# Routing six of eight token tiles beside the last attention tile

### What does this kernel compute?

```python
x = x + _L1_attn_ref(_layernorm(x, axis=-1), ...)
x = x + _L1_ffn_ref(_layernorm(x, axis=-1), ...)

def _L1_ffn_ref(x, w12, w3, gate_w):       # 8 experts, H = 512
    scores = jnp.einsum('btd,ed->bte', x, gate_w)
    topk_scores, topk_idx = jax.lax.top_k(scores, 2)
    topk_probs = jax.nn.softmax(topk_scores, axis=-1)
    ...
    h12 = jnp.einsum('btd,ehd->bteh', x, w12)
    h1, h2 = (h12[..., :H], h12[..., H:])
    hidden = jax.nn.silu(h1) * h2
    expert_out = jnp.einsum('bteh,edh->bted', hidden, w3)
    return jnp.sum(total_probs[..., None] * expert_out, axis=-2)
```

### Which lines change?

Tiles 0 to 5 form a first group, tiles 6 and 7 a second. The first group's inverse deviations are taken when tile 6 is through; its norm stands ahead of VectorE's work of attention tile 7, and its transposes, copies and logits are placed between the steps of tile 7 on TensorE and ScalarE. VectorE's choice of experts and slots for it stands behind tile 7's output and ahead of the last sum and result. GpSimd scatters tile 0 ahead of the second group's inverse deviations, then tiles 1 to 5, then 6 and 7. The second group repeats all steps with two tiles. The loads of the blocks still wait for all 16 scatters. The scattered rows, the turned tokens and the small PSUM areas have new places. The core of the diff:

```diff
+EARLY6 = TILES - 2
+GROUPS6 = ((0, EARLY6), (EARLY6, TILES))
...
-        stage6 = take(TOPK, TILES, ROW)
+        late6 = take(TOPK, TILES - EARLY6, ROW)
         y6 = [take(D) for _ in range(2)]
...
+        take = carve(region3[:, 0:3328])
+        early6 = take(TOPK, EARLY6, ROW)
+        stages6 = (early6, late6)
...
+        xTr6 = [v[:, :, :, :].rearrange("p c j q -> p c (j q)") for v in (xnT, qT)]
...
+        turned6 = (psC[:, 0:D], psS[:, 1536:1536 + D])
+        logits6 = psS[:, 1024:1024 + TILES * E1]
+        placed6 = (psS[:, 0:EARLY6 * E1], psS[:, 512:512 + (TILES - EARLY6) * E1])
+        counted6 = psS[:, 512 + (TILES - EARLY6) * E1:512 + (TILES - EARLY6 + 1) * E1]
...
+            def roots6(k, g):
+                r = slice(*GROUPS6[g])
+                pool.wait_ge(sem("var"), k + 1)
+                pool.tensor_tensor(rstd6[:, r], ve6[:, r], mhalf[:].broadcast_to((P, r.stop - r.start)), ALU.pow
+                                   ).then_inc(sem("rstd"), 1)
+
+            def scatter(t, g):
+                pool.wait_ge(sem("m6_slot"), g + 1)
+                pool.wait_ge(sem("m6_copied"), t + 1)
+                pool.wait_ge(sem("m6_gate"), g + 1)
+                for k in range(TOPK):
+                    n = k * TILES + t
+                    pool.indirect_dma_start(out=slots, out_offset=bass.IndirectOffsetOnAxis(ap=islot6[:, n:n + 1], axis=0),
+                                            in_=staged6(k, t), in_offset=None).then_inc(sem("m6_slotted"), 16)
...
+                if t == EARLY6:
+                    roots6(next(k), 0)
             root(next(k))
-
-            pool.wait_ge(sem("var"), N6 + TILES + 1)
-            pool.tensor_tensor(rstd6, ve6, mhalf[:].broadcast_to((P, TILES)), ALU.pow).then_inc(sem("rstd"), 1)
             pool.wait_ge(sem("m6_const"), 32)
...
+            scatter(0, 0)
+            roots6(next(k), 1)
+            for t in range(1, TILES):
+                scatter(t, 0 if t < EARLY6 else 1)
...
+            def token_turned(t):
+                act.wait_ge(sem("xnT_ps"), N6 + t + 1)
+                if t >= 2:
+                    act.wait_ge(sem("m6_routed_ps"), t - 1 if t <= EARLY6 else t)
+                act.activation(xTr6[t % 2], turned6[t % 2].rearrange("p (c q) -> p c q", c=KC), ACT.Copy
+                               ).then_inc(sem("xnT"), 1)
+
+            def token_copied(t):
+                act.wait_ge(sem("xn"), N6 + t + 1)
+                act.activation(staged6(1, t)[:, 0:D], staged6(0, t)[:, 0:D], ACT.Copy).then_inc(sem("m6_copied"), 1)
+
+            def ratio(g):
+                r = slice(*GROUPS6[g])
+                act.wait_ge(sem("m6_gap"), g + 1)
+                act.activation(gap6[:, r], gap6[:, r], ACT.Exp).then_inc(sem("m6_ratio"), 1)
...
             def tile(t):
                 if t + 2 < TILES:
                     turned_norm(t + 2)
+                if t == TILES - 1:
+                    token_turned(0)
+                    token_turned(1)
                 act.wait_ge(sem("a5_s"), t + 1)
                 act.activation(work5["s"], work5["s"], ACT.Exp, scale=SC_REL).then_inc(sem("a5_p"), 1)
+                if t == TILES - 1:
+                    token_turned(2)
                 attn_turned(work5, "a5", t, (psA, psB))
+                if t == TILES - 1:
+                    for n in range(3, EARLY6):
+                        token_turned(n)
                 if t + 2 < TILES:
                     biased(t + 2)
                 if t + 1 < TILES:
...
-            for t in range(TILES):
...
+            for t in range(EARLY6):
+                token_copied(t)
+            ratio(0)
+            for t in range(EARLY6, TILES):
+                token_turned(t)
+            for t in range(EARLY6, TILES):
+                token_copied(t)
+            ratio(1)
...
             def tile(t, w=work5):
+                if t == TILES - 1:
+                    tokens_normed(0, early)
                 dve.wait_ge(sem("a5_scores"), t + 1)
...
+            def tokens_normed(g, k):
+                r = slice(*GROUPS6[g])
+                dve.wait_ge(sem("m6_const"), 16)
+                ch(dve.tensor_copy(stages6[g][:, :, :, D], bc(ids6[:, r], 1, TOPK)))
+                dve.wait_ge(sem("rstd"), k + 1)
+                for t in range(*GROUPS6[g]):
+                    ts(staged6(0, t)[:, 0:D], xt(t), mv6[:, t, 0:1], rstd6[:, t:t + 1], ALU.subtract, ALU.mult
+                       ).then_inc(sem("xn"), 1)
...
+            def route(g):
+                a, b = GROUPS6[g]
+                n, r = b - a, slice(a, b)
...
+                dve.wait_ge(sem("m6_routed_ps"), b + g)
+                ch(dve.tensor_copy(logit, logits6[:, a * E1:b * E1].rearrange("p (t e) -> p t e", e=E1)))
+                other, own = bc(logit, 2, E1), bc(logit, 3, E1)
+                ch(tt(gt, other, own, ALU.is_gt))
...
+                tt(gap, top[:, 1], top[:, 0], ALU.subtract).then_inc(sem("m6_gap"), 1)
+                dve.wait_ge(sem("m6_ratio"), g + 1)
+                ch(ts(lead, gap, 1.0, None, ALU.add))
+                ch(dve.reciprocal(lead, lead))
+                ch(dve.tensor_copy(stages6[g][:, 0, :, D + 1], lead))
+                tt(stages6[g][:, 1, :, D + 1], gap, lead, ALU.mult).then_inc(sem("m6_gate"), 1)
+                dve.wait_ge(sem("m6_routed_ps"), b + g + 1)
+                ch(tt(place, placed6[g].rearrange("p (t e) -> p t e", e=E1), bc(base6, 1, n), ALU.add))
+                ch(tt(prod, pick, bc(place, 1, TOPK), ALU.mult))
+                ch(dve.tensor_reduce(slot, prod, AX.X, ALU.add))
+                dve.tensor_copy(islot6[:].rearrange("p (k t) -> p k t", k=TOPK)[:, :, r], slot).then_inc(sem("m6_slot"), 1)
...
             for t in range(TILES):
                 tile(t)
+                if t == EARLY6:
+                    early = spreads6(0)
+            route(0)
             result(TILES - 1, sum5(TILES - 1))
             dve.wait_ge(sem("a5_done"), TILES)
             ch.restart()
 
 
             spread6(TILES - 1)
...
+            tokens_normed(1, spreads6(1))
+            route(1)
...
                 corners(t)
                 if t + 1 < TILES:
                     values(t + 1)
+                if t == TILES - 1:
+                    pe.wait_ge(sem("a5_vbd"), TILES)
+                    token_turned(0)
+                    token_turned(1)
                 if t:
                     result(t - 1)
                 if t + 2 < TILES:
                 if t + 1 < TILES:
                     pe.wait_ge(sem("a5_s"), t + 1)
                     content(t + 1)
+                if t == TILES - 1:
+                    for n in range(2):
+                        logits(n)
+                        token_turned(n + 2)
                 if t:
                     pe.wait_ge(sem("a5_on"), t)
                     pe.wait_ge(sem("a5_oT"), t)
                 attn_turned(work5, "a5", t, (psA, psB))
+                if t == TILES - 1:
+                    for n in range(2, EARLY6 - 2):
+                        logits(n)
+                        token_turned(n + 2)
                 if t + 2 < TILES:
                     pe.wait_ge(sem("a5_eV"), t + 2)
                     projected(t + 2)
                 attn_weighted(work5, "a5", t, psA)
+                if t == TILES - 1:
+                    for n in range(EARLY6 - 2, EARLY6):
+                        logits(n)
                 if t + 2 < TILES:
                     positions(t + 2)
                 attn_turned_out("a5", t, psB)
...
+            def token_turned(t):
+                pe.wait_ge(sem("xn"), N6 + t + 1)
+                if t >= 2:
+                    pe.wait_ge(sem("xnT"), N6 + t - 1)
+                for c in range(KC):
+                    ins = pe.transpose(turned6[t % 2][:, c * P:(c + 1) * P], staged6(0, t)[:, c * P:(c + 1) * P], ident[:])
+                ins.then_inc(sem("xnT_ps"), 1)
+
+            def logits(t):
+                pe.wait_ge(sem("xnT"), N6 + t + 1)
+                into_out(logits6[:, t * E1:(t + 1) * E1], [xTr6[t % 2][:, c] for c in range(KC)], r6_w).then_inc(sem("m6_routed_ps"), 1)
+
+            def places(g):
+                a, b = (v * E1 for v in GROUPS6[g])
+                best = best6.rearrange("p t e -> p (t e)")
+                run = runs6[-1].rearrange("p t e -> p (t e)")
+                pe.wait_ge(sem("m6_best"), g + 1)
+                pe.wait_ge(sem("m6_const"), 16)
+                if g == 0:
+                    mm(placed6[0], below6, best[:, a:b], start=True, stop=False, skip_group_check=True)
+                    ins = mm(placed6[0][:, E1:b], ones6, run[:, 0:b - E1], start=False, stop=True, skip_group_check=True)
+                else:
+                    mm(placed6[1], below6, best[:, a:b], start=True, stop=False)
+                    mm(placed6[1], ones6, run[:, a - E1:b - E1], start=False, stop=True)
+                    ins = mm(counted6, ones6, run[:, b - E1:b], start=True, stop=True)
+                ins.then_inc(sem("m6_routed_ps"), 1)
...
```

(89 more changed lines are left out.)

### Where does the old version spend its time?

How to read it: one execution, slowest core, us unless ns; L and a number is a source line. 1 busy time by engine, 2 the same in 40 slices (tenths; PEclk the granted TensorE clock), 3 DMA queues, 4 the chain that set the end, 5 groups by cost and what they waited for, 6 DMA issues and landing times.

```text
span 1364.9 us, 30121 instructions
## 1 busy us (share of the span) xinstructions
PE 1231.6 (90%) x12488; PEld 827.3 (61%) x12488; DVE 809.4 (59%) x1801; ACT 659.7 (48%) x1110; POOL 155.2 (11%) x180
## 2 busy tenths in 40 slices
PE   5996997999999999999999999999986998429997
PEld 2674775555656666666666666666664565416664
DVE  2443885565467677767777677677764687511111
ACT  2331332333266666666666666666663554202222
POOL 0000000000010100101010010101002221042222
PEclk9997997999999999999999999999998998659999
DMA  8677000100190000000000000000002664022221
GB/s 301 267 293 225 1 1 1 48 0 0 49 261 26 26 26 2 26 26 26 26 25 13 15 25 26 26 26 2 1 2 71 205 205 155 31 82 37 43 42 13
DMA packets 47039, 91.36 MB, mean 67 GB/s; under 512 B 7490, under 2 KB 38594, under 8 KB 43588
## 3 DMA queue, kind: packets, MB, share of 16 engines
q1 hardware_dynamic: 41572, 84.63, 18.8%
q0 software_dynamic: 4080, 4.22, 1.9%
q10 hardware_dynamic: 1264, 0.72, 0.2%
HBM read 70.19 MB, written 20.28 MB: 66 GB/s over the span
## 4 chain that ended last, share of the span: by engine, by line
PE 63%; issue 24%; DVE 6%; ACT 3%; DMA 2%; POOL 1%; SPq 1%; POOLq 0%; DVEq 0%; ACTq 0%
PE psA L1824 10%; PE psS L1811 8%; PE psC L1838 7%; PE psD L1772 6%; PE psD L1779 6%; PE psS L2096 6%; PE psB L1824 4%; PE psB L1766 2%; PE psC L2114 1%; PE psB L2114 1%; PE psB L1532 1%; ACT arena L809 1%; PE psD L1532 1%; POOL moe_slots L626 1%; SPq L378 1%
## 5 line engine op out<-in xcount | busy, mean ns | idle before, releaser
L1217 DVE TENSOR_SCALAR_CACHE_REDUCE arena<-psS 128x1604 f32<-128x1604 f32 x128 | 234.1, 1829 | 160.4 <-PE psS L1811 160.3
L802 ACT ACTIVATE arena<-arena,least 128x1604 f32<-128x1604 f32 x128 | 209.0, 1633 | 29.2 <-DVE arena L1217 29.2
L1824 PEld LDWEIGHTS psA<-ident,arena 128*128 128x128 f32 x1024 | 114.6, 141 | 98.2 <-issue 68.6
L1824 PE MATMUL psA<-ident,arena 128*128 128x128 f32 x1024 | 162.7, 281 | 6.6 <-ACT arena L809 5.8
L809 ACT ACTIVATE arena<-psA 128x512 f32<-128x512 f32 x128 | 76.5, 597 | 108.4 <-PE psA L1824 108.4
L1811 PE MATMUL psS<-relbuf,region 32*128 32x400 f32 (+1 forms) x1024 | 122.2, 546 | 0.6 <-ACT relbuf L790 0.6
L1838 PE MATMUL psC<-arena 128*32 128x128 f32 (+1 forms) x3328 | 115.5, 275 | 1.0 <-DVE cT L1241 1.0
L1824 PE MATMUL psB<-ident,arena 128*128 128x128 f32 (+1 forms) x640 | 112.7, 274 | 0.0
L1772 PE MATMUL psD<-region,x_wk 128*32 128x401 f32 x984 | 105.5, 500 | 0.8 <-DVE arena L1211 0.7
L796 ACT ACTIVATE relbuf<-psD,x_k 128x401 f32<-128x401 f32 x120 | 71.5, 596 | 66.9 <-PE psD L1772 66.9
L1779 PE MATMUL psD<-x_wv,region 128*128 128x256 f32 (+1 forms) x390 | 101.5, 380 | 0.0
(11 more groups left out here) (359 smaller groups left out, 1938.9 us busy)
## 6 DMA issues: line engine op xcount, KB each, us to landing
arena<-in_ctx SPq DMA_DIRECT2D x8, 1664.0 KB, 6.9
arena<-in_ctxT SPq DMA_DIRECT2D x8, 1601.0 KB, 10.2
arena<-in_L_ffn_w SPq DMA_DIRECT2D x8, 1536.0 KB, 6.6
region<-in_ctxT SPq DMA_DIRECT2D x16, 600.0 KB, 4.2
moe_slots<-region SPq DMA_DIRECT2D x1, 9159.0 KB, 34.8
rel_scratch<-relbuf SPq DMA_DIRECT2D x18, 256.0 KB, 2.0
relbuf<-rel_scratch SPq DMA_DIRECT2D x64, 64.0 KB, 2.0
region<-in_ctxT SPq DMA_DIRECT2D x16, 200.5 KB, 2.5
```

Source lines behind the costliest of these rows:

```text
L802: act.activation(p4[p % 2], p4[p % 2], ACT.Exp, bias=least4[:, p % 2:p % 2 + 1], scale=-1.0, accum_out=total4[:, j, p:p + 1]).then_inc(sem ...
L1217: ts(p4[p % 2].rearrange("p (r k) -> p r k", r=QTR), psS[:, :].rearrange("p (r k) -> p r k", r=QTR)[:, :, 0:WQ], -1.0, None, ALU.mult, ALU ...
L1824: ins = pe.transpose((psA, psB)[g % 2][0:KEYS4[k], i_ * P:(i_ + 1) * P], p4[p % 2][:, k * P:k * P + KEYS4[k]], ident[:])
```

### What were the times without the change?

| | before |
|---|---|
| median of 3 runs | 1374.12 us |
| profiled execution, own time | 1366.71 us |
| its span in the profile | 1364.9 us |
| mean granted TensorE clock | 0.959 |
| PE busy | 1231.6 us (90%) |
| DVE busy | 809.4 us (59%) |
| ACT busy | 659.7 us (48%) |
| POOL busy | 155.2 us (11%) |

### Did it help?

The kernel now needs 1.0% less time.

| | before | after |
|---|---|---|
| median of 4 runs each | 1372.67 us (1369.23 to 1377.18) | 1357.53 us (1355.6 to 1360.64) |
| ratio after / before, 95% interval | | 0.9896 (0.9872 to 0.9921) |
| profiled execution's own time | 1366.71 us | 1357.71 us |
| its span | 1364.9 us | 1355.9 us |
| mean granted TensorE clock | 0.959 | 0.960 |

The medians differ by 15.1 us, the two profiled executions only by 9.0. The work ahead of the change is the same in both, yet the end of tile 6's output on VectorE (`onat`, the last step of an attention tile there) lies at 1154.96 us before and at 1160.23 us after. All that follows is therefore counted from this point, called the anchor. The anchor to the end of the span took 209.9 us before and 195.7 us after: 14.3 us less, near the medians' difference.

The account below looks back on a forecast made before the run. The serial routing chain closing with 16 GpSimd scatters was taken to bound the kernel. Slots at 1178.5, scatters from 1180.5, twelve done by 1197 and the last at 1202 instead of 1214.7 us save 13 us: 1361 us, 1354 to 1369.

Parts of the forecast that it names:

- the number of scatters: On GpSimd, 16 scatters of 1.26 us remain; what counts is when they start and whether they run without a gap.
- these slots are there in time: Second group's slots (tiles 6 and 7) ready at 1193.5 us, before GpSimd is free at 1197 us.
- Its terms for them: After the last sum: 6.6 us to the norm, 3.5 us of logits, 5.5 us of a small choice, giving 1193.5 us.
- the cost of the tokens' work in attention tile 7: Of 8 us for six tiles on TensorE and ScalarE, 4 to 5 delay tile 7's output, from 1164.5 to about 1169.
- The six norms on VectorE: Ahead of tile 7's scores, six norms (2.0 us) and a copy mostly fit into VectorE's 1.56 us idle time.
- the choice for six tiles: On VectorE behind tile 7's output: about 8.3 us instead of 9.5 for eight tiles, with slots at 1178.5 us.
- the last scatter 12.7 us earlier: On GpSimd, the four last scatters end at 1202 us instead of 1214.7; 13 us are saved.
- The first scatter: On GpSimd, scatters start at 1180.5 us, after slots at 1178.5 and the last sum's inverse deviation.
- the expert blocks: After the last scatter: expert blocks unchanged by the change.
- The rival that was feared most: Transposes and logits stall tile 7 at TensorE-ScalarE hand-overs; second group's choice ends scatters near 1216 us, kernel 1376 us.

### Why was the prediction right?

The main cause: the scatter of tokens, 16 indirect DMAs in a row on GpSimd at 1.26 us each, closes a serial chain during which TensorE mostly waits (busy 13.0 of the 50 us from 1165 to 1215 us in the kernel before), and the change lets it start 16.7 us earlier, 23.0 instead of 39.6 us after the output of attention tile 6. It ends 15.9 us earlier, the stage up to the kernel's end is 14.3 us shorter in the traces, and the medians fell by 15.1 us, from 1372.67 to 1357.53; 1361 was forecast, in 1354 to 1369.

The steps of the prediction, one by one:

- It took the number of scatters as unchanged and only their start as moving. This held: between the first start and the last end lie 20.1 us before and 20.9 after, the difference being the second group's inverse deviations between them (a gap of 1 us was forecast, 0.8 came). With five early scatters left out the last one ended only 3.4 us earlier, since the slots of tiles 6 and 7 then came last. The forecast that these slots are there in time was right, with 3.7 us to spare. Its terms for them, from the last sum at 1178.5 us to the norm 6.6, the logits 3.5 and a small choice 5.5, add up to 1194.1 us and not to the stated 1193.5; nothing else hangs on this. They measured 5.7, 3.5 and 5.6.
- It put the cost of the tokens' work in attention tile 7 at 4 to 5 us. That was too much: tile 7's output came 2.6 us later. The step that was mis-sized took 1.3 us a tile of tokens from a stretch of the kernel before at a granted clock of 0.50, where transposes and logits of a tile took 0.67 and 0.86 us. Beside tile 7 the clock was partly back at 1.00 (a mean of 0.74 from 1164 to 1168 us, 1.00 from 1168 to 1172); from the third tile of tokens on the transposes took 0.42 us and the logits 0.51 to 0.61 us, and part of them fell into waits for VectorE and ScalarE. The six norms on VectorE, thought to fit into an idle time, first waited for GpSimd's inverse deviations of the six tiles (1.33 us) and moved the scores by 2.0 us, so about 2.0 of the 2.6 us are theirs.
- It put the choice for six tiles at 8.3 us; it took 8.4.
- It put the last scatter 12.7 us earlier; 15.9 were measured. The first scatter was forecast at 25.5 us from tile 6's output and came at 23.0: 1.9 us of this is the smaller delay of tile 7, and 0.9 the choice, which began 0.2 us behind tile 7's output where 1.2 us were left for it; from the slots to the first scatter 2.2 us passed, 2 were forecast. The other 0.6 us are the way from the first scatter to the end of the last, 20.9 us against 21.5 in the sum, mostly rounding.
- It called the expert blocks unchanged. The first one took 1.5 us longer at its start (12 matmuls in 8.18 us instead of 6.70), as the granted clock stayed at 0.50 for longer. Such rows took 6.70 to 8.18 us in six kernels, all of which entered at 0.50 after TensorE had waited 10.9 to 27.7 us and then turned two pairs of blocks. By the Trainium skill, "TensorE: Matmul & The Clock Gate", Part 1, the gate follows how busy TensorE has been recently, and how many matmuls run slow varies between runs of one kernel; the traces fit this, but each kernel has a single trace, so whether the 1.5 us belong to the change stays open.
- So two errors partly cancel in the forecast time: the last scatter was put 3.2 us too late, and the 1.5 us lost behind it were put at nothing. The mechanism held; that the number came out as near as 3.5 us is in part luck.

What each part is worth was tried. With the split in two groups alone, all of the first group's work but its inverse deviations behind the last result, the last scatter ended 3.3 us earlier than before and the kernel took 1366.7 us (the kernel before, timed beside it and the next two, 1371.3). With the logits behind tile 7 but the choice ahead of the last sum it ended 6.4 us earlier (1360.2 us), with the logits beside tile 7 but the choice behind the last sum 10.1 us earlier (1360.3 us), and with both, as changed, 15.9 us earlier. Each counted with the other in place, the position of the logits so made 9.5 us at the last scatter and that of the choice 5.8; about 3.3 of the 9.5 us (an estimate from the traces) come from TensorE's order in the kernel with the logits behind, which had the last projection ahead of the tokens' transposes. The position of the choice fills a gap: with the choice behind the last sum VectorE had to wait 3.93 us for the final projection. The kernel medians of the two kernels between lie within each other's spread and don't order them; the traces do.

The rival that was feared most, that hand-overs at the lower clock stall tile 7 until the second group's choice ends the scatters, didn't come about: that choice would have had to come 3.7 us later before it cost anything.

The scatters cost the same whatever VectorE does: 0.96 us each and 0.30 us between two, with VectorE idle (from 1200 to 1210 us in the kernel before) and with it busy 8.36 of 10 us (from 1190 to 1200 us in the changed one). By the Trainium skill, "DMA: Bandwidth & Descriptors", section "SWDGE vs HWDGE vs iDMA", a core of GpSimd computes the descriptors of such DMAs in software. The trace fits this in that GpSimd itself is busy for each scatter; what it does in this time no run shows.

### What carries over to other kernels?

Where a chain ends in many equal, serial issues by one engine (here 16 scatters of 1.26 us), find the earliest moment at which the first could start, and split the work ahead of it so that most of the issues start there; the rest needs only to be ready before the engine gets to it, which is a check of one number against another (here 3.7 us). Work moved between the steps of another stage is priced at that stage's clock and its waits, not at those of the stretch it came from. And when two executions are compared, set both to zero at the last point ahead of the change: here 5.3 us of difference lay in front of it, a third of the effect.

### What did the hardware show that was not expected?

- The point up to which all kernels do the same work, the end of tile 6's output, lay between 1154.96 and 1160.23 us in six profiled executions. Most of the 5.3 us between the kernel before and the changed one was there by 160 us: the same addition on VectorE (`xs<-xs,psS`) started at 158.07 us before and at 161.86 after. The mean granted clock of the stretch from 120 to 160 us was 0.89 and 0.81. Just ahead of the anchor VectorE also waited 1.30 us for a DMA in the changed kernel and not in the one before. What sets either was not tried.
- A stretch after a long wait cost different kernels a different time for the same 12 matmuls: 6.70, 6.90, 7.13, 7.18, 8.17 and 8.18 us. The two longest belong to the two kernels whose scatters began earliest; whether that is more than chance was not tried.
- The scatters kept their 0.96 us beside VectorE's small operations: only the first of a run (1.19 to 1.28 us) and the one behind the inverse deviations (1.04 us) took longer, and a few others took 0.97 to 1.00 us. None of VectorE's operations beside them took over 0.5 us, so long ones were not tried.
